# Layer 1 of a graph network: K, V weights loaded one stage earlier, seven late scatters behind the barrier, edge block 0 summed beside the keys, and the edge blocks moved one block along the chunks

**Trace summary.** How to read it: one execution, slowest core, us unless ns; L and a number is a source line. 1 busy time by engine, 2 the same in 40 slices (tenths; PEclk the granted TensorE clock), 3 DMA queues, 4 the chain that set the end, 5 groups by cost and what they waited for, 6 DMA issues and landing times. The chain is left out here.

```text
span 2874.4 us, 46457 instructions
## 1 busy us (share of the span) xinstructions
PE 2230.5 (78%) x15554; PEld 1802.6 (63%) x15554; DVE 1759.3 (61%) x3878; ACT 1376.1 (48%) x3349; POOL 1613.3 (56%) x1506
## 2 busy tenths in 40 slices
PE   6787393742789989999524688777776699999998
PEld 6662253642677768767323566666665468999996
DVE  7789568997268888787659466766666521111113
ACT  3569138863213333388306157676665322444443
POOL 0366574564687777778432746777773254444440
PEclk9899697875699999999756888888887799999999
DMA  3330126001423224233361536655653142546435
GB/s 76 115 106 1 42 58 119 9 1 35 116 40 82 63 63 108 39 71 91 82 136 27 140 98 200 222 191 193 221 190 118 35 143 63 198 147 220 144 112 138
DMA packets 183710, 305.54 MB, mean 106 GB/s; under 512 B 87972, under 2 KB 139818, under 8 KB 172802
## 3 DMA queue, kind: packets, MB, share of 16 engines
q1 hardware_dynamic: 109312, 173.36, 20.7%
q0 software_dynamic: 74224, 130.05, 16.7%
HBM read 267.62 MB, written 107.85 MB: 131 GB/s over the span
## 5 line engine op out<-in xcount | busy, mean ns | idle before, releaser
L2481 POOL DMA_INDIRECT ge_near<-gat_src,s_other x432 | 486.3, 1126 | 138.4 <-issue 134.1
L4097 POOL DMA_INDIRECT he_buf<-wh_dram,s_other x392 | 387.7, 989 | 159.7 <-issue 117.8
L1027 POOL DMA_INDIRECT pl_table<-s_key,s_other x272 | 307.2, 1130 | 231.6 <-DMA pl_table<-s_key,s_other 139.0
L3404 ACT ACTIVATE x_hT<-bank,x_w 128x128 f32<-128x128 f32 x448 | 164.4, 367 | 262.6 <-PE bank L3341 231.3
L4217 ACT ACTIVATE he_buf<-he_buf,he_e 128x128 f32<-128x128 f32 x784 | 231.7, 386 | 2.5
L2860 PE MATMUL bank<-arena 128*125 128x256 f32 x800 | 199.8, 394 | 21.6 <-ACT arena L2868 21.6
L3341 PEld LDWEIGHTS bank<-x_xT,x_w 128*128 128x128 f32 x1792 | 208.7, 192 | 2.8
L3341 PE MATMUL bank<-x_xT,x_w 128*128 128x128 f32 x1792 | 209.0, 275 | 0.0
L2849 PE MATMUL bank<-XT,arena 128*128 128x250 f32 (+1 forms) x832 | 193.6, 377 | 16.2 <-PEq L74 16.2
L3351 PE MATMUL bank<-x_w,x_hT 128*128 128x256 f32 x896 | 202.5, 379 | 0.0
L4330 DVE SCALAR_TENSOR_TENSOR he_buf<-he_buf,he_cont 128x256 f32<-128x256 f32 x367 | 179.6, 489 | 29.4 <-issue 1.3
(11 more groups left out here) (802 smaller groups left out, 5959.8 us busy)
## 6 DMA issues: line engine op xcount, KB each, us to landing
he_result<-he_buf SPq DMA_DIRECT2D x24, 2080.0 KB, 7.8
XN<-s_a_dram SPq DMA_DIRECT2D x57, 512.0 KB
x_y<-arena SPq DMA_DIRECT2D x48, 224.0 KB
x_x<-zero SPq DMA_DIRECT2D x1, 7196.0 KB, 46.2
x_xs<-x_x SPq DMA_DIRECT2D x56, 128.5 KB, 2.1
ge_near<-gat_src,s_other POOLq DMA_INDIRECT x432
he_buf<-wh_dram,s_other POOLq DMA_INDIRECT x392, 2.9
arena<-x_y SPq DMA_DIRECT2D x2, 2800.0 KB
```

The costliest lines, as they stand in the source:

```text
L1027: pool.indirect_dma_start(out=self.table, out_offset=bass.IndirectOffsetOnAxis(ap=self.goal[:, c:c + 1], axis=0), in_=self.val[:, c:c + 1] ...
L2481: pool.indirect_dma_start(out=G[:, c, 0:HF + H], out_offset=None, in_=m.gat_src, in_offset=bass.IndirectOffsetOnAxis(ap=ed.other[:, c:c + ...
L3404: act.activation(self.hT[u % 2][:, f, :], m.ps[f % 4][:, 0:TS], ACT.Gelu, bias=self.rb1[u % self.B][:, f:f + 1]).then_inc(self.racted, 1)
L4097: pool.indirect_dma_start(out=buf[j][:, c, 0:HF + H], out_offset=None, in_=m.wh_dram, in_offset=bass.IndirectOffsetOnAxis(ap=ed.other[:, t ...
```

**Starting point.**

- median of three runs: 2872.45 us
- profiled execution: 2876.15 us, span 2874.4 us
- PE / DVE / ACT / POOL busy, whole span: 78% / 61% / 48% / 56%
- gathers of edge rows, L4097 on POOL: x392, 387.7 us busy, mean 989 ns, from 1604.9 to 2152.8 us
- weighing, L4217 on ACT: x784, 231.7 us busy, mean 386 ns
- column sums, L4330 on DVE: x367, 179.6 us busy, mean 489 ns
- `bank<-XT,m_w`, L4174 on PE: x416, 94.3 us busy, mean 383 ns

**Task.**

```python
# GAT of layer 1
Wh = (x @ W_w + W_b).reshape(N, H, D)
s, t = einsum('nhd,d->nh', Wh, a_src), einsum('nhd,d->nh', Wh, a_dst)
e = leaky_relu(s[src] + t[dst], 0.2)
ex = exp(e - segment_max(e, src)[src])
alpha = ex / segment_sum(ex, src)[src]
agg = segment_sum(alpha[:, :, None] * Wh[dst], src)
h_prime = where(deg > 0, agg, Wh)
# mix of layer 1: phi(x) = where(x > 0, x + 1, exp(x))
q, k, v = phi(x @ Wq + bq), phi(x @ Wk + bk), x @ Wv + bv
kv = sum over nodes of k^T v;  attention = q kv / (q . sum k)
y = layernorm(x + attention @ Wo + bo)
out = layernorm(y + relu(y @ W1 + b1) @ W2 + b2)
```

**Modification.** K's and V's weights are loaded in the stage ahead, into room that the first sorted edge lists leave. The scatters of node tiles 18 to 24 go from the stage ahead to the start of Pool's work in this stage, ahead of its gathers. Block 0 (logits, weighing, sums) is done beside the keys. Chunk c takes blocks 2c+1 and 2c+2, and nothing is left behind the last chunk. The gathers wait for `begun` (the first column of a block's sums) instead of `summed`.

```diff
 class NodesBetween:
+    LATE = 18
+        for w, name in zip(m.kv_w, ("Wk", "Wv")):
+            self.kv_loads(sp, w, io["L1_mix_" + name].rearrange("(k p) d -> p k d", p=128))
...
-        for lo, hi in self.GROUPS:
-            for t in range(lo, hi):
-                pool.wait_ge(self.kept, t + 7)
-                pool.indirect_dma_start(out=self.m.hs_placed, ...
-        pool.wait_ge(self.placed, 16 * NT)
+        for t in range(self.LATE):
+            pool.wait_ge(self.kept, t + 7)
+            pool.indirect_dma_start(out=self.m.hs_placed, ...
+        pool.wait_ge(self.placed, 16 * self.LATE)
...
 def sums_and_mix1(m, ed, spread, result, last):
-    own_blocks = lambda c: range(max(2 * c - 1, 0), 2 * c + 1) if c < LAST - 1 else (nb - 3 - (LAST - c),)
+    own_blocks = lambda c: (2 * c + 1, 2 * c + 2) if c < LAST - 1 else (nb - 1 - (LAST - c),)
...
                     if t >= R:
                         pool.wait_ge(stored[j], 16 * (t // R))
-                        pool.wait_ge(summed, t - R + 2)
+                        pool.wait_ge(begun, t - R + 2)
                     for c in range(span(t)[1] - t * BC):
                         if t >= R:
-                            behind((t - 2) // 2, (t + 1) % 2, c)
+                            behind((t - 4) // 2, (t + 1) % 2, c)
...
+                late_scatters(pool)          # seven indirect DMAs from m.late_own
+                edges.first_own(pool)
                 x.mask(pool)
                 gather(0)
                 gather(1)
-                edges.first_own(pool)
...
                 x.load_keys(sp)
+                sp.wait_ge(late_placed, 16 * (NT - NodesBetween.LATE))
+                edges.reload(sp)
                 edges.bounds(sp)
-                edges.reload(sp)
                 x.load(sp)
...  ACT
-                x.keys_scalar(act)
+                def beside(t):
+                    if t == 13:
+                        weights(0)
+                    elif 14 <= t < 22:
+                        weigh_from(0, 2 * (t - 14), 2 * (t - 13))
+                x.keys_scalar(act, beside)
...
-                weigh(nb - 2)
                 move(LAST)
                 root(LAST - 1, 1, rs[(LAST - 1) % 2])
                 hidden(LAST)
-                weigh(nb - 1)
...  DVE
-                x.keys_vector(dve, edges.goals_and_positions)
-                edges.spread(dve)
+                edges.positions(dve)
                 dve.drain()
+                def beside(t):
+                    if t == 8:
+                        edges.goals(dve)
+                    elif t == 10:
+                        edges.spread(dve)
+                        dve.drain()
+                    elif t == 12:
+                        logits(0)
+                    elif t == 15:
+                        sums_begin(0)
+                        sums_from(0, 1, 2)
+                    elif 16 <= t < 23:
+                        sums_from(0, 2 * (t - 15), 2 * (t - 14))
+                        if t == 22:
+                            dve.drain().then_inc(summed, 1)
+                x.keys_vector(dve, beside)
...
-                logits(nb - 1)
                 second_norm(LAST - 1)
-                sums(nb - 1)
```

More of the change, by code:

```diff
@@ L56, in dram, with __init__, __enter__, __exit__ @@
         return self.nc.dram_tensor(name, shape, dt).ap()
+class Held:
+    def __init__(self, m):
+        self.m = m
+    def __enter__(self):
+        self.outer, self.m.scope = self.m.scope, ExitStack()
+        return self
+    def __exit__(self, *a):
+        self.m.scope.close()
+        self.m.scope = self.outer
 class Stage:
@@ L3449, in __init__ @@
         self.placed = m.sem("h1_placed")
+        self.kv_loads = Loads(m, "h1_kv_loaded")
         (self.w_ready, self.gated, self.var_ready, self.std_ready, self.norm_ready, self.normed, self.turned, self.moved,
@@ L3490, in sync @@
         self.stored(sp, own, self.rows[:, :, D + H:])
+        sp.wait_ge(self.kv_loads.sem, self.kv_loads.all)
         sp.wait_ge(self.stored.sem, self.stored.all)
@@ L3497, in gpsimd @@
         pool.wait_ge(self.cleared.sem, 16)
-        for lo, hi in self.GROUPS:
-            for t in range(lo, hi):
-                pool.wait_ge(self.kept, t + 7)
[L3501 to L3504, removed]
-        pool.wait_ge(self.placed, 16 * NT)
+        for t in range(self.LATE):
+            pool.wait_ge(self.kept, t + 7)
+            pool.indirect_dma_start(out=self.m.hs_placed,
+                                    out_offset=bass.IndirectOffsetOnAxis(ap=self.dst_i[:, t:t + 1], axis=0),
+                                    in_=self.rows[:, t, D + H:], in_offset=None,
+                                    bounds_check=128 * self.ed.cols - 1, oob_is_err=False).then_inc(self.placed, 16)
+        pool.wait_ge(self.placed, 16 * self.LATE)
     def prepare(self, dve):
@@ L3532, in places @@
         dve.drain()
+        dve.tensor_copy(self.m.late_dst[:, :], self.dst[:, self.LATE:])
         dve.tensor_copy(self.dst_i[:, :], self.dst[:, :]).then_inc(self.dst_ready, 1)
@@ L3596, in vector @@
         add_rows(last)
+        dve.tensor_copy(m.late_own[:, :, :], self.rows[:, self.LATE:, D + self.H:])
     def scalar(self, act):
@@ L3898 @@
     HD = 32
-    WORDS = 3980
+    WORDS = 3500
     def __init__(self, m, hT):
@@ L3915, in __init__ @@
         small = Arena(hT, self.WORDS)
-        self.wk, self.wv = (small.take("m1_w" + x, [128, K2, D]) for x in "kv")
+        self.wk, self.wv = m.kv_w
         self.bkv = small.take("m1_bkv", [P, 2, D])
@@ L3929, in load_keys @@
         io = self.m.io
-        for t, name in ((self.wk, "Wk"), (self.wv, "Wv")):
-            self.loads_kv(sp, t[:, :, :], io["L1_mix_" + name].rearrange("(k p) d -> p k d", p=128))
         for i, name in enumerate(("bk", "bv")):
@@ L3957, in keys_tensor @@
         m = self.m
-        pe.wait_ge(self.loads_kv.sem, self.loads_kv.all)
         for k in range(K2):
@@ L3982, in keys_tensor, with keys_scalar @@
             outer(t)
-    def keys_scalar(self, act):
+    def keys_scalar(self, act, between):
         for t in range(NT):
@@ L3987, in keys_scalar @@
             act.activation(self.k_low[t % 2][:, :], self.k_low[t % 2][:, :], ACT.Exp).then_inc(self.kexp, 1)
+            between(t)
     def keys_vector(self, dve, between):
@@ L4018, in keys_vector @@
             finish(t)
-            if t == 8:
-                between(dve)
+            between(t)
         dve.wait_ge(self.kv_used, NT)
@@ L4068, in sums_and_mix1 @@
         S = {k: m.sem("m2_" + k) for k in names}
+        late_placed, begun = (m.sem("he_" + k) for k in ("late_placed", "begun"))
         halves = lambda bank, w: bank.rearrange("p (k c) -> p k c", k=2)[:, :, 0:w]
@@ L4099, in gather, with late_scatters @@
                                                                                     axis=0)).then_inc(rows[j], 16)
+                def late_scatters(pool):
+                    for j in range(NT - NodesBetween.LATE):
+                        pool.indirect_dma_start(out=m.hs_placed,
+                                                out_offset=bass.IndirectOffsetOnAxis(ap=m.late_dst[:, j:j + 1], axis=0),
+                                                in_=m.late_own[:, j, :], in_offset=None,
+                                                bounds_check=128 * cols - 1, oob_is_err=False).then_inc(late_placed, 16)
+                late_scatters(pool)
+                edges.first_own(pool)
                 x.mask(pool)
@@ L4208, in _, with weights @@
             def _(act):
-                def weigh(t):
+                def weights(t):
                     j = t % R
@@ L4213, in weigh, with weigh_from @@
                     act.drain().then_inc(e_exp, 1)
-                    for c in range(span(t)[1] - t * BC):
+                def weigh(t):
+                    weights(t)
+                    weigh_from(t, 0, span(t)[1] - t * BC)
+                def weigh_from(t, a, b):
+                    j = t % R
+                    for c in range(a, b):
                         for h in range(H):
@@ L4308, in logits, with sums_from, sums_begin @@
                     dve.drain().then_inc(e_ready, 1)
+                def sums_from(t, a, b):
+                    v, lo = buf[t % R], t * BC
+                    for c in range(a, b):
+                        dve.drain()
+                        dve.wait_ge(weighted, t * BC + c + 1)
+                        dve.scalar_tensor_tensor(v[:, c, 0:HF], v[:, c - 1, 0:HF], spread.cont[:, lo + c:lo + c + 1],
+                                                 v[:, c, 0:HF], ALU.mult, ALU.add)
                 def sums(t):
+                    sums_begin(t)
+                    sums_from(t, 1, span(t)[1] - t * BC)
+                    dve.drain().then_inc(summed, 1)
+                def sums_begin(t):
                     j = t % R
@@ L4326, in sums @@
                         dve.scalar_tensor_tensor(v[:, 0, f], old[:, f], e[j][:, BC, h:h + 1], v[:, 0, f], ALU.mult, ALU.add)
```

(33 more changed lines are left out.)

**Predicted.** It took POOL's row gathers as the bound: -33.6 - 3 + 10.5 + 41 - 6 = +9 us, or +2 without chunk 0's root wait, taken as +6.5. It predicted 2879 us, with 2866 to 2888 us to hold 8 times in 10.

**Effect.** Change in run time: +0.4%.

The changed kernel took 2882.38 us (median of seven runs, 2877.61 to 2891.69) beside 2872.36 us for the kernel before (2869.86 to 2875.03): a ratio of 1.004, with a 95% interval from 1.0026 to 1.0053. It is slower, by some 10 us. The profiled execution took 2879.6 us, its span is 2877.9 us.

What follows compares the result with a forecast made beforehand.

Steps and rivals of the forecast that it cites:

- the large wait that goes: POOL's standstill before block 4's gathers, until block 1's sums were done: 33.6 us, predicted to be removed.
- blocks that every chunk now needs earlier: In the chunks: each needs two blocks more before its second logits, 32 gathers or 41 us of POOL added.
- POOL's gathers bound the chunks: Behind the keys POOL's row gathers set the bound: 1.29 us each, 20.7 us per block of 16; DVE waits for them.
- the barrier would open 3 us earlier: At the stage border: the barrier no longer waits for the last scatter, but the logits' store still stands; 3 us gained.
- the tail would give 6 us: Behind the last chunk: two blocks of weighing and sums go, PE's last up and down stay; 6 us gained.
- the earlier start of the keys pays for their extra work: Keys behind the barrier: they start some 9 us earlier; block 0's DVE work and later bounds give about as much back.
- seven scatters add 10.5 us to POOL's path: On POOL ahead of the gathers: seven moved scatters of 1.5 us each, 10.5 us added to the sum.
- the wait for chunk 0's root: POOL in block 4: 6.8 us for the first chunk's root, which may or may not remain; the sum is +9 or +2 us.
- the +9 of the prediction's sum: POOL's path: -33.6 - 3 + 10.5 + 41 - 6 = +9 us if block 4 still waits for chunk 0's root.
- The way to a time that is not slower: Whole kernel: keys not held up, chunk 0 early enough, barrier 5 us earlier, tail 12 us, making 2864 us.

**Why the prediction was right, and which of its steps were not.**

**The outcome and its cause.** The forecast was slower by some 6.5 us, because the large wait that goes is paid back by blocks that every chunk now needs earlier. Measured is a ratio of 1.004 (1.0026 to 1.0053), 10 us. The main cause is the new block map. Before, POOL stood for 33.6 us in front of the gathers of block 4, while chunk 0 had one block. Now block 4's gathers follow with 9.5 us of waiting; but chunk c needs blocks 2c+1 and 2c+2 where it needed 2c-1 and 2c, two blocks of 16 gathers at 1.29 us, 41 us, further on in POOL's order. Chunks 1 to 10 take two blocks each and run at POOL's pace in both kernels, 408.1 us before and 411.3 us after, so the wait that went buys nothing there. Counted from the end of DVE's work in the stage ahead, POOL's last gather starts 22 us earlier (540.6 for 562.7 us), but POOL's idle time behind it went from 43.2 to 73.7 us, and the stage ends 8.7 us later. What is left is work moved from the end to the front: block 0 in the keys and a second block in chunk 0 make the way to chunk 1 19.7 us longer (100.5 to 120.2 us), and the tail (from chunk 12 to the next stage) and the barrier give back 11.8 and 3.6 us.

How much of it is the map's is known only roughly. With the map of before put back alone, and everything else of the change left in, the ratio was 1.0012 (0.9996 to 1.0027): by the times 0.0028 of the 0.0040 are the map's, some 8 us, and by the stretches of one profiled execution each 4 of 9 us. And the map costs this only together with what is left of POOL's waiting. With the new map kept, and POOL's waits for steps of chunks 0 and 1 (the pacing waits) left out in front of the gathers of blocks 4 to 7, the ratio was 1.0014 (1.0001 to 1.0026) and the stage 7.5 us shorter.

**That POOL's gathers bound the chunks: right.** With those pacing waits left out, POOL's 9.5 us in block 4 went and chunks 1 to 10 took 404.7 us for 411.3 us. In that kernel and in the changed one DVE waits for gathered rows in most chunks, up to 7.3 us a time. A gather keeps POOL 0.96 us (median) while the 16 DMA engines are busy for 0.62 of the time from 1720 to 2120 us, so the engines that move the bytes have room left. The Trainium skill's page "DMA: Bandwidth & Descriptors", section "SWDGE vs HWDGE vs iDMA", says that for DMAs issued from GpSimd a core computes the descriptors in software. The trace agrees in so far as every gather keeps POOL itself busy; no run here changed the bytes of a gather, so that their count alone sets the pace is not shown.

**That the barrier would open 3 us earlier: right.** With seven scatters moved behind it, DVE's wait at it went from 13.9 to 10.3 us, and with the scatters put back it was 13.7 us. SP's wait for the store of the logits, 8.6 us for 9.5 us, stayed, and POOL's last scatter is no longer what comes last.

**That the tail would give 6 us: too small, it gave 11.8 us** (51.0 to 39.2 us). The prediction let PE's last up and down stay as they were. They didn't: the last up took 6.75 us before, at a granted clock of 0.59, and 3.92 us after, at 1.00; ahead of it PE had paused for 3.72 us before and for 0.92 us after, together 5.6 us. In the kernel before, PE waited there for rows that ACT moved only when it had weighed block 23, from 2166.28 to 2175.74 us; that weighing no longer stands there. The last up, first before, then after:

```profile
2176.49 6.75 PE L4174 MATMUL bank<-XT,m_w 128*128 128x125 f32 x32 [3.72 <-ACTq L4245]
```

```profile
2186.69 3.92 PE L4201 MATMUL bank<-XT,m_w 128*128 128x125 f32 x32 [0.92 <-ACTq L4279]
```

The windows around it, first before, then after (us, PE busy, granted clock, DMA share, GB/s):

```profile
2176.00:2184.00 8.00, 6.80 (x33) 0.59 0.63 266
```

```profile
2186.00:2191.00 5.00, 3.92 (x32) 1.00 0.00 0
```

**That the earlier start of the keys pays for their extra work: wrong by 9.1 us.** The prediction put the start some 9 us earlier, out of DVE's wait from the first load to the first product, and the extra work at about as much. The weights brought the first product only 6.1 us nearer to the barrier, and from there to chunk 0 it took 80.1 us for 64.9 us. So from the barrier to chunk 0 it is 85.0 us for 75.9 us, and with the barrier's 3.6 us counted chunk 0 starts 5.5 us later against the end of the stage ahead. Two parts can be read. The seven tiles with two column sums each take some 2.9 us for 2.2, and the logits of block 0 waited 4.12 us for the first gathers, which now stand behind the late scatters. In that gap PE stopped for 5.20 us and went on at half its clock:

```profile
1634.71 0.19 DVE L4329 TENSOR_TENSOR he_e<-he_buf,he_ke 128x32 f32<-128x32 f32 x1 [4.12 <-DMA he_buf<-wh_dram,s_other]
```

```profile
1638.67 1.23 PE L3992 MATMUL bank<-m_room 125*128 125x129 f32 x4 [5.20 <-DVEq L4032]
```

```profile
1626.00:1632.00 6.00, 4.79 (x26) 1.00 1.08 335
1633.00:1638.50 5.50, 0.47 (x3) 0.77 0.45 125
1638.50:1643.00 4.50, 4.33 (x13) 0.52 0.33 90
1643.00:1648.00 5.00, 4.49 (x25) 1.00 0.40 106
```

The granted clock was 1.00 (2.4 GHz) before the pause, 0.52 (near 1.2 GHz) behind it and 1.00 again from 1643 us on; DVE waited another 2.8 us for the slow products. The Trainium skill's page "TensorE: Matmul & The Clock Gate", section "Part 1: The HAM clock gate (the "warmup" mystery)", describes a gate that lets half the pulses through when PE has been idle; the trace agrees, with 0.52 behind the 5.20 us.

**That seven scatters add 10.5 us to POOL's path: the other step that failed.** The prediction added them to the wait for chunk 0's root, as if both could count. POOL's first gather did start 10.4 us later against the end of the stage ahead. But POOL still waits for that root in block 4, for 7.2 us, and what it does earlier only shortens the wait. With all scatters put back ahead of the barrier the kernel took 1.0038 times as long as before, against 1.004: the barrier opened 3.4 us later and the keys were 2.9 us shorter. That run is a weak test, since its gathers started only 2 us earlier, and the waits in block 4 took 1 us of that up. The stage's +8.7 us then comes out near the +9 of the prediction's sum only because errors cancel: by this argument the scatters' 10.5 us don't count, the later start of chunk 0 does, and the tail gives twice what was reckoned. To that extent the size came out by luck. How much the scatters would cost with POOL never waiting stays open: with the scatters back and the pacing waits of blocks 4 to 7 gone too, the ratio was 1.001 beside 1.0014, but there POOL lost 6.4 us at a drain behind the barrier and 8.1 us to the pacing of block 8.

**The way to a time that is not slower.** It asked for keys that aren't held up, an early chunk 0, a barrier that opens 5 us earlier and 12 us from the tail, for 2864 us; by the prediction's own terms these give some 2866 us. Only the tail's 12 us came, with 11.8 us.

**What to carry to other kernels.**

When one engine sets the pace of a loop, removing its idle time in front pays only if its consumers don't ask for more of its work at the same step: here 30.9 us of waiting went, and 30.5 us came up as idle time at the end. Before reckoning a gain, write down for one iteration which piece of the pacing engine's output it needs, before and after, and count the pieces ahead of it. And where an engine waits for another at a fixed point, its work ahead of that point and the wait are not added: the longer of the two ways counts.

**What the runs showed of the hardware that was not expected.**

- A pause of PE cost twice here. After 5.20 us without work in the keys PE's next 13 matmuls ran at a granted clock of 0.52, and the last up took 6.75 us at 0.59 behind a pause of 3.72 us in the kernel before, and 3.92 us at 1.00 behind one of 0.92 us in the changed one.
- A drain on POOL behind an indirect DMA stood for up to 6.39 us. POOL builds a small mask, with a memset of 0.21 to 0.23 us and a drain behind it. The instruction behind that drain came 1.67 us later in the changed kernel, where a small gather stands ahead of the mask. It came 6.06 us later with the scatters put back, and 6.39 us later with the pacing waits left out as well; there the loads of the bounds were under way at the same time, but that they are the reason is not shown. In the kernel before, where the mask came ahead of any gather, it was 0.13 us.
